# A kernel of two attention layers and two expert layers: zero rows under the shared projection's second product, and the first group's output products ahead of the first projection

**Profile.** How to read it: one execution, slowest core, us unless ns; L and a number is a source line. 1 busy time by engine, 2 the same in 40 slices (tenths; PEclk the granted TensorE clock), 3 DMA queues, 4 the chain that set the end, 5 groups by cost and what they waited for, 6 DMA issues and landing times. The chain is left out here.

```text
span 929.0 us, 23584 instructions
## 1 busy us (share of the span) xinstructions
PE 724.3 (78%) x6243; PEld 495.0 (53%) x6243; DVE 689.3 (74%) x2193; ACT 472.0 (51%) x1688; POOL 616.2 (66%) x1113
## 2 busy tenths in 40 slices
PE   3888999999947999649999999999811479888670
PEld 1555666566533666525666666666510256567550
DVE  3787999999977465238999999999868756775333
ACT  2886888888841122125777777777700124323220
POOL 4888666666645477467888888888310466777872
PEclk9999999999975799979999999999955599999895
DMA  5211222222123333033344444433200316656568
GB/s 161 81 54 65 78 78 79 84 82 81 72 68 93 100 107 105 10 124 110 128 142 142 143 143 132 130 126 125 79 12 0 85 49 185 167 165 164 161 194 226
DMA packets 99276, 100.61 MB, mean 108 GB/s; under 512 B 24840, under 2 KB 76622, under 8 KB 99204
## 3 DMA queue, kind: packets, MB, share of 16 engines
q1 hardware_dynamic: 88852, 88.26, 29.9%
q0 software_dynamic: 6656, 9.66, 3.7%
q10 hardware_dynamic: 3696, 1.84, 0.7%
HBM read 60.84 MB, written 44.17 MB: 113 GB/s over the span
## 5 line engine op out<-in xcount | busy, mean ns | idle before, releaser
L580 ACT ACTIVATE P<-bank,mx 128x120 f32<-128x120 f32 x1024 | 276.6, 429 | 70.5 <-DVE mx L884 70.5
L479 PE MATMUL bank<-ident,P 128*120 128x128 f32 x1024 | 167.4, 286 | 28.6 <-ACT P L580 24.2
L479 PEld LDWEIGHTS bank<-ident,P 128*120 128x120 f32 x1024 | 106.2, 138 | 117.6 <-issue 72.4
L884 DVE TENSOR_REDUCE mx<-bank 128x4 f32<-128x480 f32 x256 | 150.4, 650 | 20.5 <-PE bank L461 17.3
L1782 POOL DMA_INDIRECT xg<-token_rows,tokens x64 | 68.7, 1074 | 64.1 <-DVE tokens L1836 45.2
L452 PE MATMUL bank<-bp,identr 128*128 128x480 f32 x256 | 87.3, 426 | 0.0
L1792 POOL DMA_INDIRECT expert_sums<-y,sum_rows x64 | 71.8, 1122 | 22.2 <-issue 19.2
L497 PE MATMUL bank<-PT,Vb 120*32 120x128 f32 x2048 | 82.3, 279 | 5.2 <-DVE PT L892 4.6
L684 POOL TENSOR_TENSOR Km<-Kf,kmask 128x480 f32<-128x480 f32 x64 | 63.1, 987 | 27.5 <-ACT Kf L564 26.8
L649 POOL TENSOR_TENSOR rstd<-rs,minus_half 128x1 f32<-128x1 f32 x128 | 72.7, 568 | 10.7
L461 PE MATMUL bank<-Km,qf 32*128 32x480 f32 x512 | 71.3, 626 | 3.0 <-POOL Km L684 2.9
(11 more groups left out here) (236 smaller groups left out, 1648.0 us busy)
## 6 DMA issues: line engine op xcount, KB each, us to landing
expert_sums<-zeros SPq DMA_DIRECT2D x32, 512.0 KB, 3.4
choice_rows<-zeros SPq DMA_DIRECT2D x32, 384.0 KB, 2.4
yrows<-choice_rows SPq DMA_DIRECT2D x32, 384.0 KB, 3.1
XT<-expert_sums SPq DMA_DIRECT2D x16, 512.0 KB, 6.0
XS<-expert_sums SPq DMA_DIRECT2D x16, 512.0 KB, 6.1
w<-in_w13T SPq DMA_DIRECT2D x8, 704.0 KB
token_rows<-payload SPq DMA_DIRECT2D x32, 128.0 KB, 1.7
ctx<-in_ctxT SPq DMA_DIRECT2D x64, 60.0 KB, 1.9
```

The source lines that it names most:

```text
L479: mm = nc.tensor.transpose(TB[r % 2][0:KV, S * j:S * j + S], t.P[:, r, j, :], t.ident[:])
L580: e = nc.scalar.activation(t.P[:, r, j, :], heads(SC[r])[:, j, :], ACT.Exp, bias=t.mx[:, G * r + j:G * r + j + 1], scale=-1.0)
L884: ve.tensor_reduce(t.mx[:, G * r:G * r + G], heads(SC[r]), AX.X, ALU.min).then_inc(ev.mins, 1)
```

**Starting point.**

| what | before |
|---|---|
| median of 3 runs | 932.16 us (931.07 to 935.5) |
| profiled execution | 930.74 us |
| its span in the trace | 929.0 us |
| TensorE busy (matmul) | 724.3 us, 78% of the span |
| VectorE busy | 689.3 us, 74% |
| ScalarE busy | 472.0 us, 51% |
| GpSimd busy | 616.2 us, 66% |
| mean granted TensorE clock | 0.907 |

**Task.**

```python
# E = 64, K = 6, CAP = 64, I = 88, SI = 176, D = 128
def _L0_ffn_ref(x, gate_w, gate_b, w1, w2, w3, ws1, ws2, ws3):
    ...
    xb = jnp.zeros((E, CAP, D), xf.dtype).at[se, pos].set(xf[tok], mode='drop')
    h = jax.nn.silu(jnp.einsum('ecd,eid->eci', xb, w1)) * jnp.einsum('ecd,eid->eci', xb, w3)
    yb = jnp.einsum('eci,edi->ecd', h, w2)
    ...
    y = jnp.zeros_like(xf).at[tok].add(contrib * wf[:, None])
    z = jax.nn.silu(xf @ ws1.T) * (xf @ ws3.T) @ ws2.T
    return (y + z).reshape(shape)
```

**Change tried.** GpSimd clears slot 1 of `uT` and of `ws2T` during the setup, and `project` multiplies 128 rows in both slots (80 rows of the second are zeros). In group 0 TensorE makes the output products before the shared projection, and VectorE makes the weighted output before the next batch's `uT`.

```diff
--- before.py
+++ after.py
@@ -238,6 +238,8 @@
             c.then(nc.gpsimd.memset(t.minus_half[:], -0.5))
             nc.gpsimd.iota(t.iota_s[:], pattern=[[1, K1]], base=0, channel_multiplier=0).then_inc(numbered, 1)
             c.then(nc.gpsimd.memset(t.zeros[:], 0.0))
+            c.then(nc.gpsimd.memset(t.uT[:, 1, :], 0.0))
+            c.then(nc.gpsimd.memset(t.ws2T[:, 1, :], 0.0))
             t.consts_made = c.k
             t.value_bias_made, t.out_bias_made = 5, 11
 
@@ -1242,9 +1244,8 @@
                 pe.wait_ge(s_u, 2 * b + 2)
                 for k in range(T4):
                     for c in range(2):
-                        rows = 128 if c == 0 else REST
-                        mm = nc.tensor.matmul(Z[:, D * k:D * k + D], t.uT[0:rows, c, S * k:S * k + S],
-                                              t.ws2T[0:rows, c, :], start=(c == 0), stop=(c == 1))
+                        mm = nc.tensor.matmul(Z[:, D * k:D * k + D], t.uT[:, c, S * k:S * k + S],
+                                              t.ws2T[:, c, :], start=(c == 0), stop=(c == 1))
                 mm.then_inc(s_z, 1)
 
             def places(g):
@@ -1297,10 +1298,10 @@
             for g in range(NG):
                 places(g)
                 expert_hidden(g)
-                if g + 1 < NG:
+                if 0 < g < NG - 1:
                     project(g)
                 outputs(g)
-                if g + 1 == NG:
+                if g in (0, NG - 1):
                     project(g)
                 if g + 1 < NB:
                     hidden(g + 1, 1)
@@ -1459,9 +1460,12 @@
                     dve.wait_ge(r_y, g - 1)
                 ve.tensor_tensor(t.gT[:, g % 2, :], pair(n)[1][0:I0, :], t.silu[0:I0, n % 2, :],
                                  ALU.mult).then_inc(r_u, 1)
+                if g == 0:
+                    scale(g)
                 if g + 1 < NB:
                     gated(g + 1, 0)
-                scale(g)
+                if g > 0:
+                    scale(g)
                 add_shared(g)
                 if g + LISTS < NG:
                     count(2 * (g + LISTS))
```

**Effect.** The kernel now needs 1.3% less time.

| | before | after |
|---|---|---|
| median | 933.46 us (931.07 to 935.5, 4 runs) | 920.9 us (918.3 to 923.84, 4 runs) |
| ratio, 95% interval | | 0.9867 (0.9827 to 0.9908) |
| profiled execution | 930.74 us | 918.3 us |
| its span | 929.0 us | 916.6 us |
| TensorE busy (matmul) | 724.3 us | 713.5 us |

What follows compares the result with a forecast made beforehand. TensorE was taken to set the pace. In group 0 the order's 2.5 us delay, cut to 1.1 by an earlier clock rise, met a 1.1 us gain; later groups gave nothing: 932.3 us, no change, range 929.3 to 935.8 us.

Steps and rivals of the forecast that it cites:

- TensorE set the pace of the block: Where the change acts, TensorE hardly idles between its products, and VectorE and GpSimd wait for it; in group 0 at half clock.
- the projection's even pace: Shared projection in later groups, at full clock: 48 rows assumed to take as long as 128, so padding changes nothing there.
- start the next first product 2.5 us later: Group 0, unchanged clock: 1.40 us wait for `gT`, 0.2 lost overlap, 0.9 for `uT` and handovers delay L1233 past 310.10.
- an earlier rise of the clock: Group 0's padded projection: clock rises 2.3 us in, 3.5 of its 5.80 us shrink to 2.0, L1233 only 1.1 us late.
- 1.1 us saved up to the old rise at 312.8 us: Group 0, L1233's work up to 312.8 us: at full clock 2.7 us become 1.6.
- The sum for the group was zero: Group 0: L1233 starting 1.1 us late and the 1.1 us gained at full clock cancel, about zero.

**Why the prediction was wrong.**

**The cause.** In the kernel before, the shared projection alternated products of 128 and 48 rows, and TensorE stopped loading weights at every change of size. At full clock a projection took 3.36 us with seven changes inside it, 2.78 with four, 2.19 with one and 2.00 with none: 0.19 to 0.20 us for each. The padding took away all seven in each of the eight groups. In the seven groups at full clock that gave 1.36 us each, 9.5 of the 12.4 us between the profiled executions. That TensorE set the pace of the block was said rightly, and so the saving came through whole. The Trainium skill states in TensorEngine Tiling (Array Packing), section Tiling Modes, that a change of tiling mode drains TensorE; it lists modes of 128, 64 and 32 rows. The stops seen here agree, and so does the cost of 64 rows beside 128, which is that of 48 (3.35 us). That such a change of mode is what lies behind a stop is not shown by any run.

**The step that failed.** The prediction took 48 rows to last as long as 128 "from the projection's even pace" and so gave the later groups nothing; they gave 9.5 us. A single product of 48 rows is indeed no slower: sorted by size, the projection took 2.19 us with the same products. But the even pace was the pace of a stop at every product. The trace before had two signs. In group 0 the weight loads stood idle for 0.22 us ahead of every second one. And a line of the last layer has products of the same size without alternation, at full clock:

```profile
793.92 1.11 PE L1727 MATMUL bank<-w2x,ge 128*128 128x128 f32 x8
```

Eight instructions in 1.11 us, 0.14 us each, where the projection needed 3.36/16 = 0.21 us each. The prediction used that very line (L1727), but only for what the clock did at its start.

**The order in group 0.** The prediction said that output products ahead of the projection uncover a wait and start the next first product 2.5 us later. This was right and well sized. The output products waited 1.40 us for the experts' gated values, as in group 7 of the kernel before, and the next first product 0.85 us for `uT`. With the order alone changed it started 2.6 us later and the kernel was slower by 0.4% (933.77 against 930.15 us, ratio 1.0042, 1.0006 to 1.0079). With the padding alone the kernel was 1.2% faster (ratio 0.9881, 0.9824 to 0.9937). The order is no source of the gain. What it costs beside the padding is not resolved by the medians: the two ratios, 0.9867 with both and 0.9881 with padding alone, have intervals of 0.4 to 0.6% to either side.

**The clock and the balance of group 0.** The prediction let the padding pay for the order by an earlier rise of the clock alone: 2.3 us into the padded projection, which would end 4.3 us after its start, and then 1.1 us saved up to the old rise at 312.8 us. The sum for the group was zero; it became 1.0 us shorter. The padded projection took 3.61 us. The clock had hardly a part in that, since it rose to 2.4 GHz only at about 308.9 us, 3.3 us into the projection; the stops were gone. With the order alone changed the projection took 5.86 us, all at 1.2 GHz. That is 2.25 us. The work from there to the turning of group 1's rows took 2.95 us in place of 4.27, largely at full clock, which is 1.3 us against the 1.1 forecast. So 2.6 us for the order stand against 2.25 and 1.3. The balance came out near zero partly by luck: the larger part of what paid for the order was the stops, which the prediction had at nothing. The part by the clock is one execution each, and its moments wander: in the kernel with padding alone and in the sorted one the clock had risen before group 0, and with the order alone it rose at about 316.9 us. How much of the gain an average execution owes to an earlier rise stays open.

**The range.** The 929.3 to 935.8 us left no room for a term that had been forgotten, and were narrower than the spread of single runs: the kernel before alone went from 921.86 to 934.81 us in 16 runs.

**What to carry to other kernels.**

Where TensorE sets the pace, look at the order of its product sizes before padding or splitting: count the changes between products of 128 rows and of fewer (48 and 64 were measured), and sort or pad them away. Sorting the same products left one change in a projection and brought as much as the zero rows within the noise (ratios 0.9886 and 0.9881). A product with zero rows took no longer than one without. To price a line of short products, divide its duration by its instructions and compare with another line of the same shape at the same clock; and read the idle time of the weight loads, because the busy share of the products hides such stops.

**What the runs showed of the hardware.**

- A change between products of 128 and of 48 rows inside a stream of float32 products costs 0.19 to 0.20 us at full clock, whether a projection has seven, four or one of them (3.36, 2.78 and 2.19 us against 2.00). With 64 rows in place of 48 the projection took 3.35 us.
- At half clock the stop of the weight loads is 0.22 us at each change. A projection took 5.80 us with seven changes and 4.91 us with four, so a change costs 0.30 us there.
- TensorE is shown busy without a pause from 297.74 to 312.8 us at 1.2 GHz in the kernel before: the experts' first products (88 columns), the mixed projection, the output products and the next first products. In the changed kernel the clock rose 3.3 us into the padded projection, right after two microseconds of output products.
- With the order alone changed the clock fell to 1.2 GHz and rose again twice within the block, the first time at about 347.6 us, though TensorE is shown busy in all of 344 to 352 us.
